# A four-layer graph network on eight cores: products in two steps, a shorter adjacency bias, and written-out orders for all engines

**Trace summary.** The page is one execution under the profiler, slowest core; times in us unless marked ns, Lnnn a source line. Parts: engine busy times, 40 slices in busy tenths (PEclk is TensorE's granted clock), DMA queues, the critical chain, the costliest instruction groups (busy, mean ns, idle before and its releaser), DMA issues.

```text
span 254.1 us, 6129 instructions; the slowest of 8 cores (251.8 to 254.1 us)
## 1 busy us (share of the span) xinstructions
PE 226.4 (89%) x2164; PEld 212.1 (83%) x2164; DVE 179.2 (71%) x674; ACT 187.6 (74%) x475; POOL 152.1 (60%) x187
## 2 busy tenths in 40 slices
PE   6698679966999999999999999999999989899770
PEld 6697569955899989998999999899889978798660
DVE  3258999888843552731384549999999989969674
ACT  2897996989989649879386867954976998965420
POOL 2798773788478976693257420443166965569522
PEclk9799759999799999999999999999999999999997
DMA  6994050272000140010000000000000000001002
GB/s 162 265 256 147 5 120 4 74 166 77 3 21 3 44 123 3 0 44 0 1 3 0 4 0 3 0 4 0 3 0 3 6 0 3 0 3 43 22 22 83
DMA packets 10654, 10.90 MB, mean 43 GB/s; under 512 B 768, under 2 KB 10496, under 8 KB 10496
## 3 DMA queue, kind: packets, MB, share of 16 engines
q1 hardware_dynamic: 10624, 10.50, 15.1%
HBM read 9.45 MB, written 1.05 MB: 41 GB/s over the span
## 4 chain that ended last, share of the span: by engine, by line
PE 35%; ACT 28%; DVE 15%; POOL 14%; issue 3%; DMA 3%; POOLq 0%; DVEq 0%; ACTq 0%
PE bank L751 19%; ACT e L1001 5%; PE bank L889 5%; DVE bank L1067 4%; ACT xn L973 3%; ACT p L1006 3%; PE bank L815 3%; POOL hT L734 2%; POOL rstd L690 2%; ACT xT L961 2%; ACT xn L982 2%; DVE p L1063 2%; PE bank L925 2%; DMA stage<-in_L_gnn_WcT 2%; POOL xT L724 2%
## 5 line engine op out<-in xcount | busy, mean ns | idle before, releaser
L1067 DVE CUSTOM_DVE_ANT_0 bank<-bank,bias 128x128 f32<-128x128 f32 x152 | 38.8, 326 | 14.5 <-PE bank L908 11.5
L1001 ACT ACTIVATE e<-bank,neg_max 128x128 f32<-128x128 f32 x128 | 35.7, 433 | 3.5 <-DVE neg_max L1067 3.5
L751 PE MATMUL bank<-xT,w_w 128*128 128x256 f32 x240 | 32.7, 286 | 1.3 <-DVE xT L1063 0.8
L724 POOL TENSOR_TENSOR xT<-xn,xT 128x512 fp32r<-128x512 f32 x20 | 25.7, 1290 | 9.9 <-ACT xT L961 9.9
L751 PEld LDWEIGHTS bank<-xT,w_w 128*128 128x128 f32 x240 | 29.7, 189 | 1.8 <-ACT p L1006 0.9
L751 PE MATMUL bank<-w_o,xT 128*128 128x256 f32 x192 | 28.8, 299 | 1.9 <-ACT xn L973 1.7
L689 POOL TENSOR_SCALAR var_eps<-mean_var 128x2 f32<-128x2 f32 x24 | 6.8, 283 | 39.1 <-DVE mean_var L1107 38.4
L751 PEld LDWEIGHTS bank<-w_o,xT 128*128 128x128 f32 x192 | 25.4, 197 | 2.7 <-issue 1.9
L718 POOL TENSOR_TENSOR x<-x,rows_all 128x512 f32<-128x512 f32 x16 | 20.6, 1288 | 9.2 <-PE bank L815 8.0
L889 PE MATMUL bank<-w_w,hT 128*128 128x256 f32 x192 | 25.7, 283 | 0.0
L751 PE MATMUL bank<-xT,w_q 128*128 128x256 f32 x144 | 25.1, 299 | 0.6 <-ACT xT L961 0.3
(11 more groups left out here) (95 smaller groups left out, 583.8 us busy)
## 6 DMA issues: line engine op xcount, KB each, us to landing
stage<-in_L_gnn_w SPq DMA_DIRECT2D x8, 256.0 KB, 3.6
rows_all<-in_rows SPq DMA_DIRECT2D x1, 1536.0 KB, 11.4
x<-in_x SPq DMA_DIRECT2D x4, 256.0 KB, 5.0
out<-x SPq DMA_DIRECT2D x4, 256.0 KB, 2.2
adj<-in_adj SPq DMA_DIRECT2D x4, 128.0 KB, 7.3
stage<-in_L_gnn_WcT SPq DMA_DIRECT2D x2, 256.0 KB, 3.5
stage<-in_L_gnn_Wo SPq DMA_DIRECT2D x2, 256.0 KB, 3.6
stage<-in_L_gnn_wq SPq DMA_DIRECT2D x1, 256.0 KB, 5.2
```

Source lines behind the costliest of these rows:

```text
L724: nc.gpsimd.tensor_tensor(xT[s][:, 1], full(s), xT[s][:, 0].bitcast(F32), ALU.subtract).then_inc(rest_ready.sem, 1)
L751: last = mm(dst, *pair, start=n == m == c == 0, stop=n == len(PAIRS) - 1 and c == C - 1, skip_group_check=True)
L1001: last = activation(e[:, item(s, l, i) % E_RING, g, :], by_block(u)[:, g], ACT.Exp, scale=-1.0, bias=neg_max[turn(s, l)][:, b, n:n + 1])
L1067: return V.tensor_tensor_reduce(out=scores, in0=scores, in1=mask, op0=ALU.add, op1=ALU.min, scale=-scale, scalar=GREATEST, accum_out=neg)
```

**Timings so far.**

| | us |
|---|---|
| median of 3 runs | 257.55 |
| lowest and highest run | 255.48, 257.87 |
| span of the profiled execution, first to last instruction, slowest core | 254.1 |
| spans of the eight cores in it | 251.8 to 254.1 |
| TensorE (PE) busy | 226.4 |
| ScalarE (ACT) busy | 187.6 |
| VectorE (DVE) busy | 179.2 |
| GpSimd (POOL) busy | 152.1 |

**Reference program.**

```python
# layer 0: 8-head attention with edge bias, then an MLP
nx = ln(x, ln1_g, ln1_b); q, k, v = nx @ wq + bq, nx @ wk + bk, nx @ wv + bv
bias = where(adj > 0, 0.1 * adj * adj, -inf)
x = x + softmax(q @ k.T / sqrt(32) + bias) @ v @ wo + bo
x = x + gelu(ln(x, ln2_g, ln2_b) @ w1 + b1) @ w2 + b2
# layers 1 and 2 (one module of two steps): one head, DK = 128
a = softmax(where(adj == 0, -1e10, (x @ Wq + bq) @ (x @ Wk + bk).T / sqrt(128)))
a = where(adj == 0, 0, a)                      # a row without any edge gives 0
x = ln(x + (a @ x) @ Wc.T, ln_g, ln_b)
# layer 3: 8 heads, bias 0 or -inf, then ln.  layer 4: one head over 256 features, then ln
```

**Modification.**

- Each product `k q v o h y qk u` and the scores `S` becomes two operations, the first with both products of the data's high half, the second (`k2` and so on) with the product of its low half. The first waits for the high half alone, and other work may stand between them in TensorE's order, while the bank stays held.
- The bias: `square` and `floor`, each from the adjacency alone, and `bias`, their minimum. Each stream has its own `edge` tile.
- A row without edges is found by its greatest masked score (in `p_inv`, on VectorE) instead of by a maximum over the adjacency and a multiplication on GpSimd (`gate`, gone).
- Epsilon is added and the mean is negated on VectorE, in `stats`; the shift is one operation of GpSimd instead of two.
- `centre` and `rescale` are one operation for each of the two graphs and are ordered separately.
- The waits for a free `e1` and `xw` move from TensorE's `P1` and `u` to their copies on ScalarE.
- The ranking and its offsets are gone. The orders of all five engines are written out in `ORDER`; the simulation with changed durations only merges them, assigns banks and places fillers.

```diff
+ORDER = {
...
+    "PE":
+        "T.0.0 k.0.0 T.1.0 k2.0.0 q.0.0 q2.0.0 q.1.0 k.1.0 S.0.0 T.2.0 S.0.0.1 q2.1.0 S.0.0.2 S.0.0.3 S2.0.0 k2.1.0 v.0.0 k.2.0 v2.0.0 S.1.0 "
...
+    "DVE":
+        "stats.0.0 floor.0.0 stats.1.0 square.0.0 stats.2.0 square.1.0 floor.1.0 bias.0.0 q_lo.0.0 k_lo.0.0 floor.3.0 square.2.0 square.3.0 "
...
+    def halved(name, s, l, i, high, low, *deps):
+
+        return op(name + "2", s, l, i, op(name, s, l, i, high, *deps), low)
...
-        k = op("k", s, l, 0, x, *ready[f"k{l}"], nth("S", 2, N_ITEMS - 1))
-        q = op("q", s, l, 0, x, *ready[f"q{l}"], nth("S", 2, N_ITEMS - 1))
-        v = op("v", s, l, 0, x, *ready[f"v{l}"], nth("O", 2, N_ITEMS - 1))
-        op("k_hi", s, l, 0, k)
-        op("q_hi", s, l, 0, q)
+        k = halved("k", s, l, 0, *x, *ready[f"k{l}"], nth("S2", 2, 0))
+        q = halved("q", s, l, 0, *x, *ready[f"q{l}"], nth("S2", 2, 0))
+        v = halved("v", s, l, 0, *x, *ready[f"v{l}"], nth("O", 2, N_ITEMS - 1))
+        k_hi, q_hi = op("k_hi", s, l, 0, k), op("q_hi", s, l, 0, q)
...
-            op("S", s, l, j, *((keys, queries) if j == N_ITEMS - 1 else (k, q)), ("S", s, l, j - 1) if j else nth("S", 1, N_ITEMS - 1), nth("P", 2, N_ITEMS - 1))
+            op("S", s, l, j, k_hi, q_hi, ("S", s, l, j - 1) if j else nth("S2", 1, 0), nth("P", 2, N_ITEMS - 1))
+        scores = op("S2", s, l, 0, ("S", s, l, N_ITEMS - 1), keys, queries)
...
-        op("bias", s, 0, 0, op("load_adj", s, 0, 0))
+        adj = op("load_adj", s, 0, 0)
+        op("bias", s, 0, 0, op("square", s, 0, 0, adj), op("floor", s, 0, 0, adj))
...
-                    chain.link(nc.gpsimd.tensor_scalar(var_eps[s][:, :], mean_var[s][:, :, 1], EPS, None, ALU.add))
                     power = nc.gpsimd.tensor_tensor(rstd[s][:, :], var_eps[s][:, :], minus_half[:, :], ALU.pow)
                     if l in RESCALED:
                         power.then_inc(rstd_ready.sem, 1)
                     else:
                         chain.link(power)
-                        for b in range(B):
-                            last = nc.gpsimd.tensor_scalar(shift[s][:, b:b + 1], mean_var[s][:, b, 0:1], rstd[s][:, b:b + 1], -1.0, ALU.mult, ALU.mult)
-                        last.then_inc(rstd_ready.sem, 1)
-                elif name == "gate":
-                    pool.wait_ge(*inverted.at(("p_inv", s, l, 0)))
-                    pool.wait_ge(*edged.at(("edges", s, 0, 0)))
-                    nc.gpsimd.tensor_tensor(rinv1[s][:, :], rinv1[s][:, :], has_edge[s][:, :], ALU.mult).then_inc(gated.sem, 1)
+                        nc.gpsimd.tensor_tensor(shift[s][:, :], neg_mean[s][:, :], rstd[s][:, :], ALU.mult).then_inc(rstd_ready.sem, 1)
...
-            def product(regions, low):
-
+            def product(op, regions, low):
+
+                rest = op[0].endswith("2")
+                if rest:
+                    pe.wait_ge(*low)
                 for n, (a, b_) in enumerate(PAIRS):
-                    if a:
-                        pe.wait_ge(*low)
+                    if rest != (a == 1):
+                        continue
...
+            def begun(op, high, *names):
+
+                if op[0].endswith("2"):
+                    return (op[0][:-1], *op[1:])
+                pe.wait_ge(*high)
+                if first_of[op[0], op[2]] == op:
+                    weights(*names)
+                enter(op)
+                return op
...
+                elif name == "S" and i == N_ITEMS - 1 or name == "S2":
+
+                    n = turn(s, l)
+                    if name == "S":
                         pe.wait_ge(*hi_taken.at(("k_hi", s, l, 0)))
                         pe.wait_ge(*hi_taken.at(("q_hi", s, l, 0)))
                         for h in range(HC):
                             enter(("S", s, l, h))
-                        for m, (a, k) in enumerate(PAIRS):
-                            if m:
-                                took((" kq"[m], s, l, 0))
-                            for g in range(B * C):
-                                b, c = g // C, g % C
-                                for h in range(HC):
-                                    q = slice(h * HD, (h + 1) * HD)
-                                    last = mm(by_block(("S", s, l, h))[:, g], qT[n][q, a, c, b * P:(b + 1) * P], kT[n][q, k, c, b * P:(b + 1) * P],
-                                              start=m == g == 0, stop=m == 2, skip_group_check=True)
...
+                elif name in ("square", "floor"):
+                    dve.wait_ge(*adj_in[s].at(("load_adj", s, 0, 0)))
+                    a = adj[s][:, :, :]
+                    if name == "square":
+                        V.scalar_tensor_tensor(out=edge[s][:, :, :], in0=a, scalar=0.1 / SCALE_HD, in1=a, op0=ALU.mult, op1=ALU.mult).then_inc(squared.sem, 1)
+                    else:
+                        V.tensor_scalar(bias[s][:, :, :], a, STEEP, BELOW, ALU.mult, ALU.add).then_inc(floored.sem, 1)
                 elif name == "bias":
 
-
-                    dve.wait_ge(*adj_in[s].at(("load_adj", s, 0, 0)))
-                    if first_of[name, l] != op:
-
-                        dve.wait_ge(bias_ready.sem, bias_ready.count[op] - 1)
-                    a, d, m = adj[s][:, :, :], bias[s][:, :, :], edge[:, s % 2]
-                    V.tensor_scalar(m, a, 0.0, None, ALU.max)
-                    link(V.tensor_scalar(d, a, 0.0, MASKED, ALU.is_le, ALU.mult))
-                    link(V.scalar_tensor_tensor(out=m, in0=m, scalar=0.1 / SCALE_HD, in1=m, op0=ALU.mult, op1=ALU.mult))
-                    V.tensor_tensor(d, d, m, ALU.add).then_inc(bias_ready.sem, 1)
+                    dve.wait_ge(*squared.at(("square", s, 0, 0)))
+                    dve.wait_ge(*floored.at(("floor", s, 0, 0)))
+                    V.tensor_tensor(bias[s][:, :, :], bias[s][:, :, :], edge[s][:, :, :], ALU.min).then_inc(bias_ready.sem, 1)
                 elif name == "edges":
 
-                    dve.wait_ge(*scores_ready.at(("mask", s, 0, N_ITEMS - 1)))
-                    V.tensor_scalar(bias[s][:, :, :], adj[s][:, :, :], 0.0, MASKED, ALU.is_equal, ALU.mult)
-                    link(V.tensor_reduce(out=has_edge[s][:, :], in_=adj[s][:, :, :], op=ALU.max, axis=AX.X, apply_absolute_value=True))
-                    V.tensor_scalar(has_edge[s][:, :], has_edge[s][:, :], 0.0, None, ALU.not_equal).then_inc(edged.sem, 1)
+                    dve.wait_ge(*scores_ready.last(("mask", s, 0, j) for j in range(N_ITEMS)))
+                    V.tensor_scalar(bias[s][:, :, :], adj[s][:, :, :], 0.0, MASKED, ALU.is_equal, ALU.mult).then_inc(edged.sem, 1)
...
+                        V.bn_aggr(mean_var[s][:, b, :], stats[s][:, b, :]).then_inc(spread.sem, 1)
+                    dve.wait_ge(*spread.at(op))
+                    if l not in RESCALED:
+                        V.tensor_scalar(neg_mean[s][:, :], mean_var[s][:, :, 0], -1.0, None, ALU.mult).then_inc(var_ready.sem, 1)
+                    V.tensor_scalar(var_eps[s][:, :], mean_var[s][:, :, 1], EPS, None, ALU.add).then_inc(var_ready.sem, 1)
...
+                    V.scalar_tensor_tensor(out=xn[s][:, i, :], in0=x[s][:, i, :], scalar=mean_var[s][:, i, 0:1], in1=rows[f"g{l}"],
+                                           op0=ALU.subtract, op1=ALU.mult).then_inc(centred.sem, 1)
...
+                    inverse = V.reciprocal(rinv1[s][:, :], total1[s][:, :])
+                    if l != 4:
+
+                        link(inverse)
+                        inverse = V.scalar_tensor_tensor(out=rinv1[s][:, :], in0=neg_max1[s][:, :], scalar=ALL_MASKED, in1=rinv1[s][:, :], op0=ALU.is_lt, op1=ALU.mult)
+                    inverse.then_inc(inverted.sem, 1)
```

More of the change, by code:

```diff
@@ L93 @@
             "P1_out": (270, 380), "u_out": (490, 600), "w_hi": (520, 630)},
[L94 to L98, removed]
+    "DVE": {"square": (370, 450), "floor": (220, 310), "bias": (370, 450), "edges": (220, 310), "stats": (960, 990), "T_lo": (600, 680), "k_lo": (786, 870),
+            "q_lo": (786, 870), "v_rest": (602, 680), "mask": (980, 1110), "P_lo": (598, 677), "O_out": (534, 612), "o_add": (790, 870),
+            "y_add": (609, 692), "mask1": (457, 595), "p_inv": (90, 150), "rescale": (400, 480), "centre": (400, 480), "w_lo": (600, 682)},
+    "POOL": {"consts": (850, 980), "rstd": (1000, 980), "affine": (2580, 2680), "add_row": (1240, 1300),
+             "v_low": (1110, 1140), "norm": (1010, 1055), "h_lo": (1240, 1300), "w_lo_pool": (1240, 1300), "T_rest": (1240, 1300)},
 }
@@ L212, in graph @@
         old = REPLACES.get(name)
-        free = [(old, s, 0, i) for s in range(STREAMS) for i in range(N_TILES if old == "h" else 1)] if old else []
+        free = [(old + "2", s, 0, i) for s in range(STREAMS) for i in range(N_TILES if old == "h" else 1)] if old else []
         product = op("w_mm", j, c, 0, *loads) if isinstance(src, tuple) else None
@@ L315, in step, with token @@
     return (*STEP_IN.get((name, l), STEP[name]), moved)
-def earlier(op):
-    name, s, l, _ = op
-    if in_stream(op):
```

(140 more changed lines are left out.)

204 lines of the change are left out of this document (80 added, 124 removed), and 90 rows, old and new, of tables (EARLIER_AT, EARLIER_IN, ORDER, STEPS).

**Estimate beforehand.** TensorE was taken to bound the kernel in its middle and less at its ends. The terms 1.5 + 1.5 + 1 + 0.4 + 2 = 6.4 us off 257.55 gave about 251 us, within 245 to 258 eight times in ten.

**Outcome.** The kernel takes 248.97 us (median of 4 runs, 247.49 to 250.07) against 257.0 before (4 runs, 255.48 to 257.87). The profiled execution took 250.07 us and has a span of 248.3 us on its slowest core, number 7; the other seven lie at 242.3 to 245.3. Before, all eight lay at 251.8 to 254.1.

A forecast was written before the change was run, and what follows sets the result against it.

The forecast's parts named there:

- TensorE's work is the floor, and only idle time, fillers and low clock can give something: Whole kernel: TensorE busy 226.4 of 254.1 us stays; only 28 us idle, 11.9 us fillers and lower-clock stretches can give.
- The shorter bias lets the first masks start earlier, 1.5 us: Start: two of three new bias operations wait for the adjacency alone and can be done earlier, gaining 1.5 us.
- First products fill the waits, and the clock gives back 1.5 us of the ten at half clock: Start, while masks run: TensorE is busy 8.2 us with some 4.5 us of full-clock work; 1.5 us comes back.
- Shorter inverse roots give 1 us at the end and 0.4 at the start: Both ends: roots lose GpSimd additions, one a shift half; four on the last chain give 1 us, the start 0.4.
- Separate halves close 2 us of small gaps between: Between the ends: TensorE idles some 10 us in small gaps behind many producers; separate halves close 2 us.
- The rival, that engines stall behind a late head of a list: Longer-held banks and lists fitted to assumed durations cause stalls and another low stretch: adds about 4 us, 261 us; slower by over 1%: 0.13.

**Why the prediction came out right, and where its steps were wrong.**

The forecast was 251 us (245 to 258), faster with a chance of 0.69. Measured were 248.97 us, a ratio of 0.970. **The main cause is that the orders of all engines were made anew for the new small operations. With both, and products still whole, the kernel measured 1.8 and 3.7% faster in two draws of the orders; placing the halves apart, the part that looks most like the cause, added nothing that can be told from that spread: 2.7 and 3.1% in two draws. The small operations alone brought 0.6% (0.994), new orders alone 0.5% (0.995).** In the traces the gain is slack of TensorE (idle time and filler matmuls), 38.7 us before and 30.2 after; each part alone left it at 39.4 and 39.5. That neither pays without the other rests, for the orders, on a single draw.

- *TensorE's work is the floor, and only idle time, fillers and low clock can give something.* Right. Its busy time stayed (226.4 and 226.0 us on the slowest cores), and the 8.5 us of slack account for nearly all of the 9.0 us by which the mean span shrank.
- *The shorter bias lets the first masks start earlier, 1.5 us.* Near in size. The mean over the cores went from 26.1 to 22.9 us, and with the small operations alone, on the old orders, to 24.4. On the slowest core of the profiled execution it was only 26.5 to 25.2, for a reason that the diff showed: the new order of VectorE has the fourth stream's statistics ahead of the first mask, and VectorE stood 3.8 us before an input that landed at 24.0 us. The orders do more here than the short bias: with new orders alone and the old bias, the first masks began between 19.0 and 21.2 us.
- *First products fill the waits, and the clock gives back 1.5 us of the ten at half clock.* The clock came back, the reason failed. From 25 to 45 us it was 0.66 to 0.74 on the eight cores before and 0.83 to 0.91 after, some 2 us of full clock (an estimate from these rows: 20 us, 0.72 to 0.84 in the mean). But the waits were not filled: idle time in the first 40 us was 8.7 and 8.5 us, and on the slowest core TensorE did 0.13 us of work between 25 and 30 us and then ran at 0.50. With whole products in orders of their own the clock of that stretch was 0.83 to 1.00.
- *Shorter inverse roots give 1 us at the end and 0.4 at the start.* Not contradicted, and not measured by itself. The one root behind the last addition became 0.4 us shorter. With the small operations alone, the slack behind 200 us fell from 15.3 to 13.7 us; in the change it fell to 10.1, by 5.1 us, for which the forecast had this 1 us. That is the term that it had most too small.
- *Separate halves close 2 us of small gaps between.* This is the step that failed in its reason. From 40 to 200 us the slack fell by 3.7 us, from 7.8 to 4.1, more than was forecast. But a kernel with whole products and orders of its own took 247.6 us and also had only 5.9 us there. What fills a wait is any other operation that the order puts there; it need not be half a product. In the two draws with separate halves the slack of this stretch was 6.5 and 5.4 us, with whole products 5.9 and 8.3.
- *The rival, that engines stall behind a late head of a list*, named a real effect: the late statistics are such a head. VectorE stood 3.8 us before them on the slowest core and 3.1 on one of the faster ones. It did not turn the result.

So the sum of 6.4 us is near the measured 8.0 partly by luck: the forecast looked for most of the gain at the start (1.5, 1.5 and 0.4 us), where the slack did not fall, and had 1 us for the end, where 5.1 us fell. The joint effect of orders and operations was not in it.

Undoing one part in place would have misled. With the change's own lists and whole products the kernel took 265.8 us (second steps moved forward) and 261.9 us (first steps moved back, one execution); with the new operations and separate halves under the old ranking it took 295.6 us. Each says that a fixed order fits only the operations that it was made for, and none says what the part is worth. The comparison with equal search on both sides does.

Still open is why the new orders alone stayed at 0.995. That is one draw, and draws of one form differed by 1.9%. What it won at the start and the end it lost between 80 and 160 us, where idle time and fillers rose from 1.1 to 6.1 us. Its plan put in 14.6 us of fillers, against 7.7 and 7.6 us with new operations and whole products. It also went by the durations that the kernel before assumes, while the kernels with new operations have changed ones. Whether the fillers, the assumed durations or the longer small operations held it back was not tried. How much comes from centring each graph by itself, and from the two waits moved to ScalarE, was not separated from the rest of the operations either.

**What to carry to other kernels.**

A kernel with a fixed order on every engine is a fit of order to operations. Changing the operations without the order, or the order without the operations, measures the fit and not the worth of the part; to judge a part, make the order anew for both sides with the same effort, and draw twice, since here two draws of one form differed by 1.9% and the two forms by 0.2%. Compare all cores and not the slowest alone: on the slowest core the first masks seemed hardly earlier, on the mean of the cores they were by 3 us. Count filler work together with idle time, or a lower idle time looks like a gain. And look in each list for an operation that waits for a late transfer ahead of work that is ready.

**What the runs showed of the hardware.**

**A short idle moment met a clock drop on three cores of eight.** In the kernel after, TensorE waits 1.3 us for `kT` on all eight cores, between 184 and 189 us. On cores 0, 5 and 7 the clock then fell to half for several microseconds, on the other five it did not. Core 7 first, then core 1:

```profile
185.00:190.00 5.00, 3.74 (x44) 3.04 (x42) 4.97 (x16) 4.12 (x11) 3.70 (x5) 1.00 0.02 5
190.00:195.00 5.00, 5.00 (x54) 4.82 (x54) 4.30 (x22) 4.08 (x12) 4.16 (x4) 0.53 0.00 0
195.00:200.00 5.00, 5.00 (x46) 4.91 (x46) 2.51 (x13) 2.90 (x8) 0.00 (x0) 0.79 0.00 0
```
```profile
185.00:190.00 5.00, 3.82 (x71) 3.53 (x72) 4.88 (x21) 4.46 (x10) 4.84 (x6) 1.00 0.02 5
190.00:195.00 5.00, 5.00 (x56) 4.92 (x55) 4.91 (x24) 5.00 (x17) 1.98 (x3) 1.00 0.00 0
```

The two stretches cost core 7 some 5.0 x 0.47 + 5.0 x 0.21 = 3.4 us of full clock. That is an estimate from these rows. Such a stretch alone does not set the span: core 5 lost as much there and ended only 1.0 us behind core 1. The whole span times what the mean clock lacks to full gives 10.2 us on core 7, 8.6 on core 0, 6.8 on core 5 and 5.8 on core 1 (clocks 0.959, 0.965, 0.972 and 0.976). The spans of these four stand in the same order, at 248.3, 245.3, 243.9 and 242.9 us; the other four (5.6 to 7.6 us, spans of 242.3 to 244.5) keep no such order. The two levels seen are full (2.4 GHz) and half (1.2 GHz). The Trainium skill, "TensorE: Matmul & The Clock Gate", section "What's actually happening", says that the gate lets through a share of the pulses by how busy the engine has been; the trace agrees in that these falls follow idle time, 0.50 behind 0.13 us of work in five at the start; near 185 us the same wait brought a fall on three cores and none on five.

**A small operation of VectorE took 1.38 us instead of 0.29 beside GpSimd.** In the kernel before, core 5 (start, us, engine, line, operation):

```profile
22.02 2.63 POOL L718 TENSOR_TENSOR x<-x,rows_all 128x512 f32<-128x512 f32 x2
...
22.14 1.38 DVE L1086 TENSOR_SCALAR bias<-adj 128x256 f32<-128x256 int32 x1
...
23.56 1.38 DVE L1087 SCALAR_TENSOR_TENSOR edge<-edge 128x256 f32<-128x256 f32 x1
```

The medians of these two lines are 0.293 and 0.426 us. Both times VectorE ended about when an addition of GpSimd did (1.31 us each). So of the 1.31 and 1.39 us at which the two bias operations stand in the chain of waits, most was probably a wait for GpSimd and not the price of bias work; in the kernel after, one of the four squares still takes 1.51 us beside a median of 0.42. The Trainium skill, "SBUF — State Buffer", section "Terms", describes a pair of SBUF ports for which VectorE and GpSimd arbitrate and which one holds for a whole instruction; the durations here agree with that.
